# The last two stages of a four-layer kernel as one program, with the last half's gate in two sets of four tiles

**Trace summary.** The page is one execution under the profiler, slowest core; times in us unless marked ns, Lnnn a source line. Parts: engine busy times, 40 slices in busy tenths (PEclk is TensorE's granted clock), DMA queues, the critical chain, the costliest instruction groups (busy, mean ns, idle before and its releaser), DMA issues. The chain is left out here.

```text
span 2380.0 us, 33830 instructions
## 1 busy us (share of the span) xinstructions
PE 2038.2 (86%) x13199; PEld 1635.6 (69%) x13199; DVE 1337.5 (56%) x2445; ACT 979.8 (41%) x1942; POOL 370.9 (16%) x308
## 2 busy tenths in 40 slices
PE   6699699999899999999999884699936677785886
PEld 3499578888687888888888772598824464653554
DVE  2766446887766355464553214756455545544974
ACT  2244455565444444544454221345332454553222
POOL 1377001333100000000000001367500000000000
PEclk7799799999999999999999995799966857997988
DMA  2654113223014212112000110744281001001000
GB/s 81 221 164 112 43 36 107 96 89 101 1 52 104 36 36 78 18 36 78 18 22 1 39 41 0 242 125 110 34 205 36 2 19 36 18 18 38 1 11 25
DMA packets 111160, 150.45 MB, mean 63 GB/s; under 512 B 6856, under 2 KB 93431, under 8 KB 110616
## 3 DMA queue, kind: packets, MB, share of 16 engines
q1 hardware_dynamic: 99836, 130.14, 18.4%
q0 software_dynamic: 11168, 18.18, 3.9%
HBM read 124.08 MB, written 24.22 MB: 62 GB/s over the span
## 5 line engine op out<-in xcount | busy, mean ns | idle before, releaser
L1748 DVE TENSOR_TENSOR m_h_lo<-m_hf,m_h_hi 128x512 fp32r<-128x512 f32 x256 | 173.8, 691 | 310.9 <-ACT m_hf L1723 307.1
L1720 ACT ACTIVATE m_h_hi<-m_h_ps,m_bT 128x512 fp32r<-128x512 f32 x256 | 177.0, 691 | 366.8 <-PE m_h_ps L394 347.1
L639 POOL DMA_INDIRECT token_sums<-e_y,slot_row x56 | 183.9, 3285 | 104.9 <-DVE e_y L747 84.7
L1723 ACT ACTIVATE m_hf<-m_h_ps,m_bT 128x512 f32<-128x512 f32 x256 | 175.0, 684 | 0.0
L709 ACT ACTIVATE e_h_hi<-e_h_ps,e_b1T 128x320 fp32r<-128x320 f32 (+1 forms) x128 | 78.0, 609 | 163.6 <-PE e_h_ps L394 133.2
L1433 DVE TENSOR_TENSOR c_h_lo<-c_hf,c_h_hi 128x512 fp32r<-128x512 f32 x120 | 92.0, 774 | 87.4 <-ACT c_hf L1389 86.8
L770 DVE TENSOR_TENSOR e_h_lo<-e_hf,e_h_hi 128x320 fp32r<-128x320 f32 (+1 forms) x128 | 72.6, 585 | 112.3 <-ACT e_hf L712 106.6
L1282 POOL TENSOR_TENSOR cT<-cT,c_yg 128x128 f32 x88 | 77.4, 879 | 265.1 <-DVE c_yg L1451 252.0
L1386 ACT ACTIVATE c_h_hi<-c_h_ps,c_b 128x512 fp32r<-128x512 f32 x88 | 62.2, 707 | 106.5 <-PE c_h_ps L394 105.9
L394 PE MATMUL m_y_ps<-m_h_hi,l_w_1hi 128*128 128x512 f32 x256 | 100.2, 391 | 3.4 <-issue 3.4
L394 PE MATMUL m_y_ps<-m_h_hi,l_w_0hi 128*128 128x512 f32 x256 | 99.7, 390 | 1.4 <-ACT m_gT L1734 1.4
(11 more groups left out here) (664 smaller groups left out, 5461.2 us busy)
## 6 DMA issues: line engine op xcount, KB each, us to landing
cT<-in_L_ffn_W_dram SPq DMA_DIRECT2D x30, 1024.0 KB, 5.2
res<-in_L_cond_ew_dram SPq DMA_DIRECT2D x22, 1024.0 KB, 5.1
cT<-in_L_ffn_w_dram SPq DMA_DIRECT2D x16, 1024.0 KB, 5.1
res<-gates_rows SPq DMA_DIRECT2D x8, 1024.0 KB, 15.6
l_mod<-modulation_rows SPq DMA_DIRECT2D x16, 512.0 KB, 6.7
token_rows<-d_tok SPq DMA_DIRECT2D x2, 2112.0 KB, 10.8
token_sums<-res SPq DMA_DIRECT2D x2, 2048.0 KB, 7.5
res<-token_sums SPq DMA_DIRECT2D x8, 512.0 KB, 7.4
```

Of the source, the lines that this page charges most:

```text
L639: pool.indirect_dma_start(out=sums, out_offset=bass.IndirectOffsetOnAxis(ap=st.slot_row[0:r, e, j:j + 1], axis=0), in_=y[0:r, e % 2, j, :] ...
L1720: act.activation(hs[0][:, f, :], h_ps[:, f % HB, :], ACT.Relu, bias=bT[:, at:at + 1])
L1723: act.activation(hf[:, f % HB, :], h_ps[:, f % HB, :], ACT.Relu, bias=bT[:, at:at + 1]).then_inc(act_done, 1)
L1748: dve.tensor_tensor(hs[1][:, f, :], hf[:, f % HB, :], hs[0][:, f, :].bitcast(F32), ALU.subtract).then_inc(h_ready, 1)
```

**Old kernel.**

| what | us |
|---|---|
| time, median of 3 runs (2379.50 to 2382.35) | 2381.79 |
| profiled execution: its own time | 2381.77 |
| profiled execution: span | 2380.0 |
| the last tile of the second projection is evicted, start | 2156.22 |
| first rounding of the last program starts on VectorE | 2174.99 |
| its weight loads are issued | 2174.93, 2175.32 |
| its first and second eviction through Silu start | 2190.52, 2197.29 |

**Reference program.**

```python
# end of _L3_cond_ref
ff = plin(plin(xm, w_f1, b_f1), w_f2, b_f2)
ff_t = g_mlp * logmap0(ff)
return mobius_add(residual, expmap0(ff_t))
...
# _L3_ffn_ref
def fp4_linear(x, w):
    xq = fp4_quant_dequant(x)
    wq = fp4_quant_dequant(w)
    return jnp.einsum('bsk,nk->bsn', xq, wq)
gate = fp4_linear(x, w_gate)
y = fp4_linear(x, w_up)
h = jax.nn.silu(gate) * y
return fp4_linear(h, w_down)
...
x = x + _L3_ffn_ref(_L3_cond_ref(...), ...)
```

**Change tried.** The last program's instructions move into the block of the conditioned stage, so that the block's end, the clearing and the new program's start between them are gone. Its tiles lie in room that the conditioned stage no longer uses, each with a semaphore value that says when that room is free, and its two weight loads stand at the end of the same queue of transfers. VectorE rounds the first four input tiles in six pieces, two pieces behind each of the first three tiles of the second projection. The last half's gate is done in two sets of four tiles: the first within the second projection, behind its tiles 12, 13 and 14, the second after it. TensorE turns the last stage's first tile and makes its gate and up products right after the projection; ScalarE's part of the last stage, after that first input copy, and VectorE's stand behind the second set's moves. The lines left out below are the last program's, which are the old ones but for names and waits, and the change from eight to four tiles in the slices of the gate's small operations.

```diff
+Room = namedtuple("Room", "weights down x hidden hq xT hT y ps")
+Free = namedtuple("Free", "weights down x hidden hq xT hT_y y_banks")
+
+
+def fp4_steps(dve, link, x, m, scale, inv, out, done):
+
+    link(dve.tensor_reduce(scale, x, AX.X, ALU.max, apply_absolute_value=True))
+    link(dve.tensor_scalar(scale, scale, 1.0 / 6.0, 1e-12, ALU.mult, ALU.max))
+    link(dve.reciprocal(inv, scale))
+    yield
+    link(dve.scalar_tensor_tensor(out=x, in0=x, scalar=BELOW, in1=bc(inv, 2, QB), op0=ALU.mult, op1=ALU.mult))
+    link(dve.tensor_scalar(m.bitcast(U32), x.bitcast(U32), EXPONENT, None, ALU.bitwise_and))
+    link(dve.tensor_scalar(m, m, 1.0, GRID, ALU.max, ALU.mult))
+    yield
+    link(dve.tensor_tensor(x, x, m, ALU.add))
+    link(dve.tensor_tensor(x, x, m, ALU.subtract))
+    dve.tensor_tensor(out, x, bc(scale, 2, QB), ALU.mult).then_inc(done, 1)
+    yield
+
+
+LastStage = namedtuple("LastStage", "sync tensor scalar vector")
+
+
+def last_stage(sem, st, src, res, out, turned_gu, turned_dn, room, free):
...
+    def sync(sp):
+        sp.wait_ge(*free.down)
+        sp.dma_start(room.down, turned_dn).then_inc(dn_in, 16)
+        sp.wait_ge(*free.weights)
+        sp.dma_start(room.weights[:, 0:KC * GU], turned_gu).then_inc(gu_in, 16)
+        for p in range(PAIRS):
+            sp.wait_ge(y_done, p + 1)
+            sp.dma_start(out_rows[p], y[:, p % 2, :, :]).then_inc(stored[p % 2], 16)
+        for i in range(2):
+            sp.wait_ge(stored[i], 16 * (PAIRS // 2))
+
...
+        def rest():
+            pe.wait_ge(gu_in, 16)
+            pe.wait_ge(dn_in, 16)
+            for i in range(NT + LAG):
+                if i == LAG:
+                    pe.wait_ge(*free.y_banks)
+                if i >= LAG:
+                    turn_hidden(i - LAG)
+                if i < NT:
+                    gate_up(i)
+                if i + 1 < NT:
+                    turn_in(i + 1)
+                if i >= LAG:
+                    down(i - LAG)
+
+        return turn_in, rest
...
+        def keep_in(t):
+            if t == 0:
+                act.wait_ge(*free.xT)
+            act.wait_ge(x_turned, t + 1)
+            if t >= 2:
+                act.wait_ge(gu_made, t - 1)
+            act.activation(xT[:, t % 2, :, :], x_ps[:, 0:KC, :], ACT.Copy).then_inc(x_kept, 1)
+
...
+        def rest():
+            act.wait_ge(*free.hidden)
+            act.wait_ge(*free.hT_y)
+            for i in range(NT + LAG):
+                if i >= LAG:
+                    keep_hidden(i - LAG)
+                if i < NT:
+                    keep_gate_up(i)
+                if i + 1 < NT:
+                    keep_in(i + 1)
+                if i >= LAG:
...
+        def quant_in(p):
+            if p >= 2:
+                dve.wait_ge(x_turned, 2 * (p - 1))
+            x = src[:, 2 * p:2 * p + 2, :].rearrange("p t (n q) -> p (t n) q", q=QB)
+            yield from fp4_steps(dve, link, x, in_blocks(x_m), x_scale, x_inv,
+                                 xq[:, p % 2, :, :].rearrange("p t (n q) -> p (t n) q", q=QB), x_quanted)
+            dve.wait_ge(x_quanted, p + 1)
+
...
+        def first_pairs():
+            dve.wait_ge(*free.x)
+            for p in range(2):
+                yield from quant_in(p)
+
+        def rest():
+            dve.wait_ge(*free.hidden)
+            dve.wait_ge(*free.hq)
+            for p in range(PAIRS):
+                quant_hidden(p)
+                if p + 2 < PAIRS:
+                    for _ in quant_in(p + 2):
+                        pass
+                if p >= 3:
+                    add(p - 3)
+            for p in range(PAIRS - 3, PAIRS):
+                add(p)
...
             yield "wo", t
 
-    def gated(first):
-        for m in range(first, first + HALF):
+    def gated(first, count=HALF):
+        for m in range(first, first + count):
             yield "gate", m
             if m > first:
                 yield "dot", m - 1
-        yield "dot", first + HALF - 1
...
@@ -2468,25 +2685,45 @@
         yield "f2", (t, 1)
         if t + 1 < NT:
             yield "f2_turn", (t + 1, 1)
-    yield "gate_len", 3
-    yield from gated(NT + HALF)
-    yield "tanh", 3
-    yield "gate_fac", 3
-    yield from moved(range(NT + HALF, 2 * NT), False)
-
-
-def l3_cond(nc, sem, st, x, back, dst, w, ada_rows):
+        if t < HALF + 3:
+            yield "last_quant", 2 * (t - HALF)
+            yield "last_quant", 2 * (t - HALF) + 1
+        if t == NT - 4:
+            yield "gate_len", 3
+        if t == NT - 3:
+            yield from gated(NT + HALF, CHUNK)
+        if t == NT - 2:
+            yield "tanh", 3
+            yield "gate_fac", 3
+            yield from moved(range(NT + HALF, 2 * NT - CHUNK), False)
+    yield "last_in", 0
+    yield "gate_len", 4
+    yield from gated(2 * NT - CHUNK, CHUNK)
+    yield "tanh", 4
+    yield "gate_fac", 4
+    yield from moved(range(2 * NT - CHUNK, 2 * NT), False)
+
+
+def l3_phase(nc, sem, st, x, back, dst, w, ada_rows, out, turned_gu, turned_dn):
...
 
+        room = Room(weights=mod[:, :, :, :].rearrange("p i c n -> p (i c n)"), down=w_qkv[:, :, :].rearrange("p c n -> p (c n)"),
+                    x=e[:, :, :, :, :, :].rearrange("p i g c j q -> p (i g c j q)"), hidden=wide[:, :], hq=f1_room[:, :],
+                    xT=w_o[:, :, :].rearrange("p c n -> p (c n)"), hT=w_f2[:, :, :].rearrange("p c n -> p (c n)"),
+                    y=qT[:, :, :, :, :].rearrange("p i c j q -> p (i c j q)"), ps=ps[:, :, :])
+        free = Free(weights=(v_done, 2 * NT), down=(q_made, qkv_before(NT)), x=(weighed, NT), hidden=(g_turned, 2 * NT),
+                    hq=(f_made, 2 * NT), xT=(wo_made, NT), hT_y=(g_made, 2 * NT), y_banks=(y_done, NT))
+        ffn = last_stage(sem, st, dst, st.res, out, turned_gu, turned_dn, room, free)
...
 
         @block.gpsimd
...
 
+            last_in, last_rest = ffn.tensor(pe)
             stages = dict(qkv_turn=qkv_turn, qkv=qkv_part, attn_turn=attn_turn, score=score, weigh=weigh, wo_turn=wo_turn, wo=wo,
-                          f1_turn=f1_turn, f1=f1, f2_turn=f2_turn, f2=f2)
+                          f1_turn=f1_turn, f1=f1, f2_turn=f2_turn, f2=f2, last_in=last_in)
             for stage, i in l3_order():
                 if stage in stages:
                     stages[stage](i)
+            last_rest()
 
         @block.scalar
...
             def gate_len(h):
-                act.wait_ge(squared, square.of["wo", HALF * (h + 1) - 1] if h < 2 else square.of["f2", HALF * (h - 1) - 1])
-                act.activation(half(nu, h), half(nu2, h), ACT.Sqrt).then_inc(nu_rooted, 1)
+                act.wait_ge(squared, square.of["wo", gate_ends[h] - 1] if h < 2 else square.of["f2", gate_ends[h] - NT - 1])
...
                                          op1=ALU.add).then_inc(y_done, 1)
 
+            first_pairs, last_rest = ffn.vector(dve)
+
+            def last_quant(i):
+                dve.wait_ge(moved, NT + HALF)
+                next(first_pairs, None)
+
             stages = dict(stats=stats, norm_len=norm_len, norm_log=norm_log, norm_var=norm_var, norm_scale=norm_scale, norm=norm,
                           norm_clip=norm_clip, qkv=qkv_part, qkv_sum=qkv_sum, head_len=head_len, head_fac=head_fac,
...
                     stages[stage](i)
+            for _ in first_pairs:
+                pass
             dve.wait_ge(moved, 2 * NT)
+            last_rest()
 
 
...
-        l3_cond(nc, sem, st, st.res, SumsBack(sums, *y_out, res_in[1]), spare, dict(zip(names, w("L3_cond_", *names))), ada_rows)
-        sem.layer_end()
-        l3_ffn_phases(nc, sem, st, spare, st.res, out, turned_gu, turned_dn)
+        l3_phase(nc, sem, st, st.res, SumsBack(sums, *y_out, res_in[1]), spare, dict(zip(names, w("L3_cond_", *names))), ada_rows, out, turned_gu, turned_dn)
```

More of the change, by code:

```diff
@@ L1 @@
+from collections import namedtuple
 from contextlib import ExitStack
+from itertools import accumulate
 import numpy as np
@@ new lines, with parts, tensor, turn_in @@
+LastStage = namedtuple("LastStage", "sync tensor scalar vector")
+def last_stage(sem, st, src, res, out, turned_gu, turned_dn, room, free):
+    last_rows, rows_of = LAST_ROWS, hidden_rows
+    PAIRS = NT // 2
+    LAG = 4
+    guT, dT = room.weights[:, 0:KC * GU].rearrange("p (c n) -> p c n", c=KC), room.down.rearrange("p (j d) -> p j d", j=HC)
+    def parts(ap, *sizes):
+        ends = list(accumulate(sizes))
+        return [ap[:, end - n:end] for end, n in zip(ends, sizes)]
+    xq, x_m, x_scale, x_inv = parts(room.x, 4 * D, 2 * D, 2 * D // QB, 2 * D // QB)
+    silu, up, hid, h_m, h_scale, h_inv = parts(room.hidden, 4 * HID, 4 * HID, 2 * HID, 2 * HID, 2 * HID // QB, 2 * HID // QB)
+    xq = xq.rearrange("p (i t d) -> p i t d", i=2, t=2)
+    silu, up = (ap.rearrange("p (i t h) -> p i t h", i=2, t=2) for ap in (silu, up))
+    hq = room.hq[:, 0:4 * HID].rearrange("p (i t h) -> p i t h", i=2, t=2)
```

(134 more changed lines are left out.)

78 lines of the change are left out of this document (removed).

**Forecast.** The end was taken as set by a serial stretch: gate, new program, weights, two gate and up products. The first hidden product was to start 10.6 to 13.5 us earlier, rounding costing up to 1: likeliest 2370 us, range 2365 to 2376.

**Outcome.** About level: a run takes 0.39% less time than it did.

With the change the kernel takes 2372.28 us (median of 5 runs, 2368.84 to 2380.24); the kernel before, timed beside it, takes 2382.35 us (5 runs, 2379.50 to 2383.69). The ratio is 0.9961, with a 95% interval of 0.9942 to 0.9979: about 10 us faster (by that interval 5.0 to 13.8), as forecast (2370, range 2365 to 2376).

The account below looks back on a forecast made before the run.

Parts of the forecast that it names:

- the start of the first hidden product: Last stage, VectorE: taken as the measure, 2198.84 us before; forecast at 2185.3 to 2188.2, 10.6 to 13.5 us earlier.
- the rounding pieces: VectorE within the second projection: pieces of 3 to 4 us each time, in gaps of 3.41, may cost up to 1 us.
- the gate's end: Second set's last move, behind the projection: forecast near 2175.6 us on the timeline, 19.4 us behind the projection's last matmul.
- the second product: Last stage's second gate and up product on TensorE: starts near 2178.7 and takes 5.0 to 7.9 us after idling.
- tile 15's eviction: VectorE's eviction of the last projection tile: delayed from 2156.2 to about 2161.7 behind the first set's factors and moves.
- a square root table load: Second set of the gate, behind the projection: a table load new on this path, costing 1.28 us.
- four scalings instead of eight: Second set of the gate, behind the projection: four scalings take about 3 us instead of 5.9.
- saves time only in part: First set's gate, moved into the projection: partial saving, because VectorE reaches the last projection tile behind that set's factors and moves.
- the 1.4 us of the program's start: Between the gate's last move (2173.54) and the first rounding: the last program's start, 1.4 us, counted as removed.
- TensorE's wait for the load: Before the first gate and up product: a load that TensorE waits for, counted as removed up to the Silu eviction at 2190.52.
- as before: Behind the first hidden product: VectorE's rounding and TensorE were to go on unchanged.
- The fear that gate work between the projection's tiles stalls TensorE: Second projection: gate work stalls TensorE at each tile and low clock persists into the last stage, about 2387 us; slower 0.03.

**Why the prediction was right, and which of its steps was not.**

**The main cause.** The kernel became about 10 us faster (ratio 0.9961, 0.9942 to 0.9979) because the last stage's first work, the rounding of its first four tiles and its first gate and up product, moved off the serial path: the rounding into VectorE's idle time within the second projection, the product under the gate. Shown by putting this alone back behind the gate, with the single program, the early weights and the two sets left in: the kernel then took 2384.22 us, against 2382.84 for the kernel before, so no gain was left (ratio 1.0004, 0.9995 to 1.0014). With the product alone put back it took 2376.33 us. In the traces the stretch from the end of the second projection's last matmul to the first hidden product (VectorE's multiplication behind the second gate and up product) is 42.66 us before, 29.69 with the change, 43.57 with both put back and 36.32 with the product put back.

**The stretch that decides.** The prediction took the start of the first hidden product as the measure and foresaw it 10.6 to 13.5 us earlier, less up to 1 us for the rounding pieces. Counted from the projection's end it came 13.0 us earlier. Its terms: the gate's end 19.4 us behind the projection's last matmul, measured 18.16; the second product 5.0 to 7.9 us, measured 7.43; tile 15's eviction some 5.5 us late, measured 4.61; a square root table load of 1.28 us new behind the projection, measured 1.28; four scalings instead of eight, 3 us, measured 2.9 (2166.29 to the root at 2169.22); the rounding pieces up to 1 us, measured nothing, since TensorE was busy for 30.22 of the 30.22 us up to the projection's end. So the gate's end came 1.2 us sooner than the sum had it, most of it by the eviction, and the second product stood near the slow end of its bounds.

**The step that failed: what the two sets save.** The prediction said that moving the first set's gate into the projection "saves time only in part". It saved nothing, and the prediction's own sum said so: it put the gate's end 19.4 us behind the projection, where the kernel before had it at 17.36. The gate's last move ends 18.16 us behind the projection with two sets and 17.36 before; with one program and the gate in one set the kernel took 2370.42 us (ratio 0.9957, 0.9943 to 0.9970), with a stretch of 29.66 us against 29.69, and the two sets alone in the old two programs gave a ratio of 1.0004 (0.9993 to 1.0015). The step that failed is this balance: what no longer stands behind the projection was not set against what the move adds there. Four scalings and four moves less behind the projection are worth 5.2 us; against them stand 4.61 us for an eviction that VectorE, working in order, reaches only behind the first set's factors and moves, and 1.28 us for the square root's table, since the first set's tanh had put its own table in that place. That these two together are the reason was tested: with only the first set's scalings and dot products left within the projection, and one root, tanh, factor chain and eight moves behind it, tile 15 was evicted at once, the gate ended 14.48 us behind the projection, the stretch was 26.06 us and the time 2365.96 us (ratio 0.9927, 0.9909 to 0.9944). The forecast of the time did not suffer, because its sum carried the late eviction and the table load as costs.

The Trainium skill's page "ScalarE: Activation LUTs", section "What ACT_TABLE_LOAD costs", gives about 1283 ns for the load and about 1380 ns more for a drain with every switch to a different set. The trace agrees with the first figure (1.28 us) and shows nothing of the second: the load at 2175.87 starts 0.01 us behind the activation before it, and the eviction at 2177.17 starts 0.02 us behind the load. So 1.28 us is what a switch costs on this path.

**Program start and weights.** The prediction counted the 1.4 us of the program's start and TensorE's wait for the load among what is removed. Both are gone in the traces, but by themselves they showed no gain. With the rounding and the first product late, the way from the last move's end to the first product's start was 6.5 us instead of 9.1, and this was offset by Silu's table load behind the first product (about 1.3 us), a second product at a lower clock (6.69 instead of 5.00 us) and the two sets (the gate's end 0.9 us later). One program is also what lets VectorE round early; early rounding in two programs was not tried.

**Behind the first hidden product.** The prediction let the rest go on "as before". In the two profiled executions it takes 181.16 us before and 182.59 after, and the projection ends 2.04 us later after, ahead of anything that the change moves. The granted clock differed too: 0.78 in the stretch from 1820 to 1850 before and 0.61 after, and 0.84 in the last 34 us before and 0.71 in the last 35.5 us after; that it is the cause was not tested. So these two executions differ by 9.5 us and not by 13.0. The change's own median moved by 10.1 us, 2.9 less than the stretch, and of this no cause was isolated; but the interval of its gain, 5.0 to 13.8 us, holds 13.0. In the five kernels made from the change or from the kernel before, the median moved by what the stretch did to within 0.6 us (with the gate in one set by 12.4 against 13.0, with the first set's scalings alone early by 16.9 against 16.6), so the stretch is the measure that the prediction took it for.

**The other side.** The fear that gate work between the projection's tiles stalls TensorE did not come true: TensorE is busy for 11.22 of the 11.22 us from 2147.00, where that gate work begins, to the projection's end, at a granted clock of 1.00. The low clock did not last either: the third gate and up product, at 2188.10, took 5.00 us.

**What to carry to other kernels.**

When two stages follow each other, look for the next stage's first work that depends on nothing new and put it where the engine that does it waits: here 13 us of the stretch, with the rounding in the idle time that VectorE's timeline showed in front of every eviction and the product in TensorE's idle time under the gate. Before work of the end is put forward on an engine that works in order, see what stands behind it there: a part done early that holds back the last tile's eviction, or switches a table that is needed again, can cost all that it saves. Put forward only what fits into the idle time in front of the last tile: here the scalings alone brought the gate's end from 18.16 to 14.48 us behind the projection.

**What the runs showed of the hardware that was not expected.**

The same gate and up product (16 matmuls of 128x352) took 4.97 to 5.00 us at a granted clock of 1.00 and 6.69 to 7.90 us at a lower one, each time behind idle time of TensorE, but not in step with it. In the changed kernel it took 7.90 us (clock 0.63) after 5.83 us idle and 7.43 (0.67) after 6.52; with the gate in one set 4.97 (1.00) after 1.26 and 7.89 (0.63) after 13.53; with the first product put back behind the gate 6.69 (0.74) after only 2.91, when the product before that gap had itself run at a low clock (0.69). Duration times clock is 4.95 to 4.98 us in each of these five, so the granted clock accounts for the differences. A clock between 0.5 and 1.0 is a mixture of the two rates, 1.2 and 2.4 GHz: in the gap of 2159.0 to 2164.2 of the changed kernel the granted clock was still 0.92, and the product that followed it ran for the most part at the low rate. The Trainium skill's page "TensorE: Matmul & The Clock Gate", Part 1, says that the throttled rate is the default and that activity releases it. These rows agree in so far as the slow products stand behind idle time and the one that follows two of them in the changed kernel, at 2188.10, ran at 1.00. So moving the product under the gate did not take its slow start away in the changed kernel: ScalarE copied the first turned tile only behind the late eviction, so TensorE idled before the first product, and ScalarE's gate work let it idle before the second.

ScalarE's table load for Silu stood under the first product in the kernel before (at 2181.28, while that product was still to come) and behind it in the two runs that put the product back behind the gate within one program (at 2199.87 after 7.66 us of waiting for TensorE, and at 2182.29 after 7.38 us). What decides its place was not tried.
